# Where the small scales of a layer norm are formed: three operations of VectorE become three of GpSimd

### What is the reference?

```python
x = L0_attn_x                                    # (8, 1024, 256) f32
x = x + 0.5 * ffn(layernorm(x), ...)             # mixture of 64 experts, top 2, and a shared expert
x = x + attention(layernorm(x), ...)
x = x + 0.5 * ffn(layernorm(x), ...)

def ffn(hidden, rms_w, gate_w, w13, w2, sw_gate, sw_up, sw_down):
    x = hidden * rsqrt(mean(hidden ** 2) + 1e-6) * rms_w
    probs = softmax(x @ gate_w.T)                # top 2 of 64 experts for each token
    ...
    shared = silu(x @ sw_gate) * (x @ sw_up) @ sw_down
    return moe_out + shared + hidden
```

### What was edited?

The roots' step on GpSimd also multiplies the mean by a constant tile of signs (-0.5 and -1.0), which gives `signed_mean`. A new `scales(g)` on GpSimd, right behind `roots(g)`, waits for the root and the signed mean, forms the scale `c` by one operation and both shifts by one product of 128x8. VectorE's `scales` with its three operations and its waits goes away. `statistics(g)` gets a wait on the scales of group g-2, since the mean is now read by GpSimd. ScalarE reads its shifts from the new tile and waits for two signals in place of three.

```diff
-        b, c, d = [[sb(f"{name}{s}", [P, GT]) for s in range(F)] for name in ("b_", "c_", "d_")]
+        c = [sb(f"c_{s}", [P, GT]) for s in range(F)]
+        signed_mean, shift = [[sb(f"{name}{s}", [P, 2, GT]) for s in range(F)] for name in ("signed_mean", "shift")]
...
                 if g >= F:
                     pool.wait_ge(normed, g - F + 1)
-                    pool.wait_ge(scales_ready, 3 * (g - F + 1))
+                mean = mean_var[g % F][:, :, 0].unsqueeze(1).broadcast_to([P, 2, GT])
+                pool.tensor_tensor(signed_mean[g % F][:, :, :], mean, consts["signs"][:, :].rearrange("p (a t) -> p a t", a=2), ALU.mult).then_inc(signed, 1)
                 pool.tensor_tensor(root[g % F][:, :, :], under[g % F][:, :, :], consts["minus_half"][:, :].rearrange("p (a t) -> p a t", a=2), ALU.pow).then_inc(rooted, 1)
+
+            def scales(g):
+
+                s = g % F
+                pool.wait_ge(rooted, g + 1)
+                pool.wait_ge(signed, g + 1)
+                pool.tensor_scalar(c[s][:, :], root[s][:, 0, :], 0.5, 1.0, ALU.mult, ALU.add).then_inc(scales_ready, 1)
+                pool.tensor_tensor(shift[s][:, :, :], signed_mean[s][:, :, :], root[s][:, :, :], ALU.mult).then_inc(scales_ready, 1)
...
                 if g + 3 < GROUPS:
                     roots(g + 3)
+                    scales(g + 3)
...
-                    act.activation(base[g % RB][:, t, :], x_in[g % RX][:, t, :], ACT.Identity, bias=d[s][:, t:t + 1], scale=c[s][:, t:t + 1]).then_inc(based, 1)
+                    act.activation(base[g % RB][:, t, :], x_in[g % RX][:, t, :], ACT.Identity, bias=shift[s][:, 0, t:t + 1], scale=c[s][:, t:t + 1]).then_inc(based, 1)
...
+                if g >= F:
+                    dve.wait_ge(scales_ready, 2 * (g - F + 1))
...
-            def scales(g):
-
-                s = g % F
-                mean, r1, a = mean_var[s][:, :, 0], root[s][:, 0, :], root[s][:, 1, :]
-                dve.wait_ge(rooted, g + 1)
-                if g >= F:
-
-                    dve.wait_ge(normed, g - F + 1)
-                dve.tensor_scalar(c[s][:, :], r1, 0.5, 1.0, ALU.mult, ALU.add).then_inc(scales_ready, 1)
-                dve.scalar_tensor_tensor(d[s][:, :], mean, -0.5, r1, ALU.mult, ALU.mult).then_inc(scales_ready, 1)
-                dve.scalar_tensor_tensor(b[s][:, :], mean, -1.0, a, ALU.mult, ALU.mult).then_inc(scales_ready, 1)
...
                 shared_hidden(g)
                 places(g)
-                if g + 3 < GROUPS:
-                    scales(g + 3)
```

More of the change, by code:

```diff
@@ L188, in dispatch @@
         xn_stored, base_stored = [sem(f"xn_stored{s}") for s in range(RN)], [sem(f"base_stored{s}") for s in range(RB)]
-        bn_done, aggr_done, under_ready, rooted, scales_ready = sem("bn_done"), sem("aggr_done"), sem("under_ready"), sem("rooted"), sem("scales_ready")
+        bn_done, aggr_done, under_ready, rooted, signed, scales_ready = sem("bn_done"), sem("aggr_done"), sem("under_ready"), sem("rooted"), sem("signed"), sem("scales_ready")
         based, normed, weighed = sem("based"), sem("normed"), sem("weighed")
@@ L282, in _ @@
             roots(0)
+            scales(0)
             roots(1)
+            scales(1)
             weigh(0)
             roots(2)
+            scales(2)
             weigh(1)
@@ L301, in normalise @@
                 s = g % F
-                act.wait_ge(scales_ready, 3 * (g + 1))
+                act.wait_ge(scales_ready, 2 * (g + 1))
                 if g >= RB:
@@ L310, in normalise @@
                 for t in range(GT):
-                    last = act.activation(xn[g % RN][:, t, :], x_in[g % RX][:, t, :], ACT.Identity, bias=b[s][:, t:t + 1], scale=root[s][:, 1, t:t + 1])
+                    last = act.activation(xn[g % RN][:, t, :], x_in[g % RX][:, t, :], ACT.Identity, bias=shift[s][:, 1, t:t + 1], scale=root[s][:, 1, t:t + 1])
                 last.then_inc(normed, 1)
@@ L447, in _ @@
                 variances(g)
-            scales(0)
             statistics(2)
-            scales(1)
             variances(2)
-            scales(2)
             for g in range(GROUPS):
@@ L2212, in constants @@
         "iota_c": affine[:, 2:4, :].rearrange("p a t -> p (a t)").bitcast(bf16), "partition": sb("partition", [P, 1]),
-        "minus_half": sb("minus_half", [P, 2 * GT]),
+        "minus_half": sb("minus_half", [P, 2 * GT]), "signs": sb("signs", [P, 2 * GT]),
     }
@@ L2221, in _ @@
         def _(pool):
-            fills = [("eye", 0.0), ("earlier", 1.0), ("ones", 1.0), ("zeros", 0.0), ("minus_half", -0.5)]
+            fills = [("eye", 0.0), ("earlier", 1.0), ("ones", 1.0), ("zeros", 0.0), ("minus_half", -0.5), ("signs", -1.0)]
             for name, value in fills:
@@ L2227, in _ @@
                                base=0, pattern=[[-1, P]], channel_multiplier=1).then_inc(filled, 1)
+            pool.memset(c["signs"][:, 0:GT], -0.5).then_inc(filled, 1)
             pool.affine_select(out=c["earlier"][:, :], in_=c["earlier"][:, :], compare_op=ALU.is_gt, fill=0.0,
@@ L2233, in _ @@
                           allow_small_or_imprecise_dtypes=True).then_inc(filled, 1)
-            pool.wait_ge(filled, len(fills) + 5)
+            pool.wait_ge(filled, len(fills) + 6)
     return c
```

### What did one profiled run look like?

One profiled execution on the slowest core, in us unless ns is written; L12 is line 12 of the kernel. 1 busy time (PEld: TensorE's weight loads), 2 busy tenths in 40 slices (PEclk: granted clock), 3 DMA queues, 4 the chain that ended last, 5 costly groups with the idle time before them and its releaser, 6 DMA issues.

```text
span 2215.4 us, 32427 instructions
## 1 busy us (share of the span) xinstructions
PE 1978.3 (89%) x11044; PEld 1675.5 (76%) x11044; DVE 1324.0 (60%) x3515; ACT 1085.1 (49%) x1988; POOL 1105.9 (50%) x1202
## 2 busy tenths in 40 slices
PE   6886888779999999999999999999999972888887
PEld 4665788658888888888888878878888862887754
DVE  6996555355576566576576575565565442554467
ACT  6774666434454454454454354444453442555643
POOL 5665666453245545545545645645525316555500
PEclk9998999989999999999999999999999985999999
DMA  8433888792032021121121210110100202888778
GB/s 274 144 105 129 269 272 275 245 301 61 1 96 67 30 95 38 59 95 41 56 89 31 73 43 21 52 39 20 58 10 20 86 10 67 274 274 287 240 250 280
DMA packets 236405, 270.06 MB, mean 122 GB/s; under 512 B 25489, under 2 KB 186322, under 8 KB 236242
## 3 DMA queue, kind: packets, MB, share of 16 engines
q1 hardware_dynamic: 199122, 192.40, 27.7%
q0 software_dynamic: 28672, 67.22, 9.3%
q10 hardware_dynamic: 8448, 8.39, 1.1%
HBM read 150.35 MB, written 117.57 MB: 121 GB/s over the span
## 4 chain that ended last, share of the span: by engine, by line
PE 60%; DVE 8%; issue 5%; ACT 4%; POOL 1%; DMA 1%; another core or an unknown queue 1%; SPq 0%; ACTq 0%; DVEq 0%; POOLq 0%
PE attention_ring L1926 20%; PE attention_acc L1956 13%; PE attention_acc L1946 8%; DVE attention_hid_l L1659 2%; PE attention_work L2016 2%; PE attention_work L1999 2%; PE attention_work L2032 2%; PE attention_work L2036 2%; PE attention_acc L2139 2%; PE attention_ring L2129 2%; PE attention_ring L2165 2%; PE attention_acc L2129 1%; PE attention_work L1914 1%; PE attention_ring L2116 1%; PE attention_work L1973 1%
## 5 line engine op out<-in xcount | busy, mean ns | idle before, releaser
L1659 DVE TENSOR_TENSOR attention_hid_l<-attention_gelu,attention_hid_h 128x512 fp32r<-128x512 f32 x384 | 284.5, 741 | 504.4 <-ACT attention_gelu L1303 320.3
L1300 ACT ACTIVATE attention_hid_h<-attention_ring,home_b 128x512 fp32r<-128x512 f32 x384 | 264.2, 688 | 572.6 <-PE attention_ring L1926 500.0
L1303 ACT ACTIVATE attention_gelu<-attention_ring,home_b 128x512 f32<-128x512 f32 x384 | 261.7, 682 | 0.0
L1956 PE MATMUL attention_acc<-attention_hid_h,home_w_h 128*128 128x512 f32 x512 | 203.9, 398 | 21.0 <-DVE home_room L1685 18.7
L1926 PE MATMUL attention_ring<-attention_n_t_h,home_w_h 128*128 128x512 f32 x512 | 206.0, 402 | 1.4 <-DVE attention_n_t_l L1651 1.4
L1926 PE MATMUL attention_ring<-attention_n_t_l,home_w_h 128*128 128x512 f32 x512 | 201.7, 394 | 0.0
L1926 PE MATMUL attention_ring<-attention_n_t_h,home_w_l 128*128 128x512 f32 x512 | 201.6, 394 | 0.0
L1956 PE MATMUL attention_acc<-attention_hid_l,home_w_h 128*128 128x512 f32 x512 | 200.3, 391 | 0.0
L1956 PE MATMUL attention_acc<-attention_hid_h,home_w_l 128*128 128x512 f32 x512 | 200.2, 391 | 0.0
L1147 POOL DMA_INDIRECT home_room<-expert_rows,routing_slots x128 | 135.9, 1061 | 98.3 <-issue 53.8
L648 POOL DMA_INDIRECT experts_xg<-xn_rows,routing_affine x128 | 141.8, 1108 | 71.9 <-PE experts_ps_t L741 35.3
(11 more groups left out here) (277 smaller groups left out, 5247.1 us busy)
## 6 DMA issues: line engine op xcount, KB each, us to landing
experts_w<-in_L_ffn_w SPq DMA_DIRECT2D x64, 256.0 KB
expert_rows<-experts_y SPq DMA_DIRECT2D x64, 256.0 KB
slot_rows<-const_zeros SPq DMA_DIRECT2D x16, 1024.0 KB
token_rows<-const_zeros SPq DMA_DIRECT2D x16, 1024.0 KB
home_room<-in_L_ffn_w SPq DMA_DIRECT2D x64, 256.0 KB
home_room<-slot_rows SPq DMA_DIRECT2D x64, 256.0 KB
final_y_rows<-token_rows SPq DMA_DIRECT2D x32, 512.0 KB, 7.4
dispatch_x_in<-in_L_attn_x SPq DMA_DIRECT2D x16, 512.0 KB, 7.1
```

The costliest lines, as they stand in the source:

```text
L1300: act.activation(hid[n % PARTS][0][:, :], ring[n % RING][:, :], ACT.Gelu, bias=b1[:, m, c:c + 1])
L1303: act.activation(gelu[n % GELUS][:, :], ring[n % RING][:, :], ACT.Gelu, bias=b1[:, m, c:c + 1]).then_inc(ring_free, 1)
L1659: dve.tensor_tensor(hid[n % PARTS][1][:, :], gelu[n % GELUS][:, :], hid[n % PARTS][0][:, :].bitcast(fp32), ALU.subtract).then_inc(hid_read ...
L1956: last = pe.matmul(acc[e % 3][:, :], w2[m][wp][:, c, k * P:(k + 1) * P], hid[s][xp][:, :], start=(c == 0 and q == 0), stop=(c == FC - 1 an ...
```

### How long did it take before?

| | |
|---|---|
| median of 3 runs | 2216.04 us (2206.85 to 2218.53) |
| the profiled execution | 2217.58 us, its span 2215.4 us |
| PE busy | 1978.3 us (89% of the span) |
| DVE busy | 1324.0 us (60%) |
| ACT busy | 1085.1 us (49%) |
| POOL busy | 1105.9 us (50%) |

### Faster or slower?

| | before | after |
|---|---|---|
| median of 9 runs each | 2212.29 us (2200.9 to 2218.53) | 2201.07 us (2191.9 to 2208.98) |
| last operation of VectorE in the dispatch starts | 201.08 us | 188.75 us |
| first gate and up matmul of the experts starts | 213.86 us | 200.56 us |
| steady group of the dispatch | 10.93 us | 10.09 us |

The account below looks back on a forecast made before the run. VectorE was taken to set the dispatch's pace, with PE next at 9.5 us a group. Between gains of 18 us and 8 us it took 1.0 to 1.1 us a group, 14 us in all: likeliest 2202 us, range 2192 to 2216.

Parts of the forecast that it names:

- Time and direction: Whole kernel: likeliest 2202 us, 14 us less; faster by over 0.5% at 0.55, within 0.5% at 0.38.
- The standstill: Dispatch, VectorE: the last 128x4 shift lasts 2.31 us because it waits behind GpSimd's 2.35 us addition.
- Who inherits it: Dispatch, VectorE: the gap or the cast, moved forward into GpSimd's long operations, may stand still instead, losing 2.3 us.
- The sum: Dispatch: VectorE sheds 2.98 us a group; 1.0 to 1.1 us a group is expected as gain, 14 us in all.
- The number between two cases: Dispatch: 1.0 to 1.1 us a group, 14 us in all, taken between gains of 18 us and 8 us.
- a case in which nothing inherits the standstill: Dispatch: PE's bound limits the gain to 1.4 us in each of some 13 steady groups, 18 us.
- The second case: Dispatch: a small VectorE operation loses 2.3 us; VectorE needs about 10.3 us, gaining 0.6 us a group, 8 us.
- GpSimd's share: Dispatch, GpSimd: three small operations at 0.32 us add 1.0 us a group, 7.4 to about 8.4 us, below PE.
- the rival for a slower kernel: Dispatch, GpSimd: new operations cost 1.65 us each, 12.4 us a group, about 2236 us; slower by over 0.5%: 0.07.
- TensorE's bound: Dispatch, PE: idles 1.4 us a group for VectorE's indices, so a group can't fall much below 9.5 us.
- The ceiling: Dispatch: at most 1.4 us gained in each of some 13 steady groups, 18 us.

### Why was the prediction right, and where its account was not?

The main cause, stated outright: a loop between two engines sets the pace of the dispatch. GpSimd's work for a group runs in series, from the counts to the end of a 2.35 us addition; small operations of VectorE that meet this addition stand still until it ends; what VectorE still has to do from there to the sum of the masks (the sum that GpSimd's next counts need) is a tail, in which GpSimd idles. Before the change the last of the two shifts stood still, and `max` and `max_index` lay behind it: 8.08 us of chain and 2.85 us of tail. After it the gap (the subtraction of the two best logits) stands still, `max` and `max_index` are done by then, and GpSimd has three operations more: 8.69 and 1.40 us. A group falls from 10.93 to 10.09 us.

- **Time and direction.** Forecast were 14 us less; 11.2 us less were measured, at a ratio of 0.9949 (0.9929 to 0.9969). In the profiled executions, by the start of the sum of the masks, the first three groups gave 1.8 us, the 11 periods from the third to the fourteenth group 9.4 us and the last two 1.1 us, 12.3 us together. The rest of the 2.2 ms program varies by more than that between executions.
- **The standstill.** The prediction read the 2.31 us of a 128x4 shift as standing behind GpSimd's addition. That is shown: with the addition cut to 128x64 elements the shift took 0.15 us, and so it did with the full addition when the shifts were placed out of its way. The page "SBUF — State Buffer" of the Trainium skill, section "Who interferes with whom", says that a VectorE instruction with two SBUF inputs contends with a GpSimd instruction that reads SBUF, and that the later one blocks fully. The trace agrees, with this 2.31 against 0.15 us.
- **Who inherits it.** The prediction said that the gap or the cast might take the standstill over, at 2.3 us. The gap did, at 2.27 us; with the gap moved away it was the cast, at 2.16 us, and the group stayed at 10.09 us.
- **The sum.** It went by VectorE's load: the scale and the two shifts come off with 2.98 us, and the operation that inherits the standstill puts up to 2.3 us back on. As bookkeeping this comes out. The gap rose from 0.14 to 2.27 us, and 10.93 - 2.98 + 2.13 = 10.08 us, where 10.09 us were measured: VectorE's rows, waits included, fill a group before and after (19.56 and 19.53 of 20 us). As a cause it doesn't hold, since VectorE's busy time counts its waiting as work. With all three operations kept on VectorE, but placed so that they never met GpSimd's long operations, a group took 9.95 us and the ratio was 0.9935 (0.9910 to 0.9960). With the scale alone put back on VectorE, where it stood still for 1.12 us, a group became shorter (9.92 us), since the gap then stood only 1.06 us. ScalarE idled about 2 us for this scale, so that ScalarE got its scales earlier isn't the cause either.
- **The number between two cases.** The prediction had a case in which nothing inherits the standstill (1.4 us a group, 18 us) and one in which an operation loses 2.3 us (0.6 us a group, 8 us), and took 1.0 to 1.1 us a group, 14 us, between them, without a mechanism for the middle. The second case came, with 0.84 us a group. That the middle lay near the 11.2 us measured is partly luck.
- **GpSimd's share.** The prediction took GpSimd's new operations to be free, as it came out below TensorE in load, at 0.32 us each. They lie on the loop. They are shorter, 0.19 to 0.20 us in the rows, but they cost 0.61 us a group; done twice, they brought a group to 10.53 us. So the rival for a slower kernel looked at the right engine, at a price of 1.65 us for each operation that didn't come.
- **TensorE's bound.** It was set at 9.5 us a group, from TensorE's idle time before the indices. With the short addition a group ran at 9.03 us, with TensorE busy 20.00 of 20 us: that idle time is not all that TensorE can give back. The ceiling was 1.9 us a group, not 1.4.

A better order exists: with the statistics moved ahead of the gap, and the roots and scales ahead of the counts on GpSimd, a group took 9.24 us and the kernel 0.9904 (0.9884 to 0.9924) of the time before. The statistics alone, without the move on GpSimd, left a group at 10.11 us.

### What carries over to other kernels?

When a tiny operation of VectorE lasts as long as a big one of GpSimd and ends with it, it is waiting, and taking it away hands the wait to the next operation that meets the same neighbour. Look for the loop: the long engine's chain from one release to the next, and the tail that the other engine adds behind it. Shorten the chain, move work out of the tail, or let the long engine do something in the tail; a busy share of 98% says nothing on which of the two engines is the one that has to be relieved.

### What did the runs show of the hardware that was not expected?

- Not only operations with two inputs stand still behind GpSimd's 128x1024 addition. A cast with one input of 128x8 took 2.16 us, and a tensor-scalar operation with one input of 128x4 took 1.92 us. The page "SBUF — State Buffer" of the Trainium skill, section "Who interferes with whom", lists casts and tensor-scalar operations among those that can take both ports; these rows fit that.
- Statistics, `max`, a reduction and an operation with one input in PSUM don't wait. With the statistics moved ahead of the gap, and the roots ahead of the counts, four tiles of statistics took 1.38 us inside the addition; they took 1.40 us without it. Inside GpSimd's 128x1024 multiplication four `max` took 0.61 us and a reduction 0.69 us, as they do outside it, and the product of `chosen` with the places in PSUM took 0.68 us.
- GpSimd's power of 128x8, 1.65 to 1.71 us long, doesn't hold VectorE up: with the roots ahead of the counts, a comparison with two SBUF inputs that started 0.04 us behind it took 0.71 us in each of eight groups, against 0.69 us otherwise, and the power took 1.71 us against 1.65 us. The Trainium skill, page "SBUF — State Buffer", section "SBUF: two separate sides", says that whichever of the two engines starts first gets the shared ports for the whole instruction. For this operation the measurement says otherwise.
